# Mixture gates in halves, position products behind the first scores, and the residual scaled in PSUM

## What was changed

In the mixture, gates are made, copied, and passed through the leaky step in two halves in two banks; the first layer of the position MLP is one GpSimd operation instead of a product, its centring comes before the gates, and two filler products go. The first attention computes its masked keys in halves and its scores by sequence; the position rows of the second layer, the constant part of the residual and the centred weights come behind the scores, the centred weights in banks 6 and 7. The mask of the values and the second position gate move from VectorE to GpSimd. W1 and W3 are split as follows: high parts 0 to 3 on VectorE and 4 to 7 on ScalarE (before, number 3 on VectorE and the others on ScalarE), low parts 0 to 5 on GpSimd and 6 and 7 on VectorE (before 0 and 1 on VectorE). The second attention's first output products go ahead of its second half of values. In the expert loops the residual stays unscaled in its bank, the experts' weights are multiplied by the deviation instead, and the last operation scales the sum.

```diff
...
+    sp.dma_start(wqkv_sb[:], w_qkv).then_inc(d["wqkv"], 16)
...
-    sp.dma_start(wqkv_sb[:], w_qkv).then_inc(d["wqkv"], 16)
...
-    sp.dma_start(w13_sb[:, 0:E // 2, :], w13[:, 0:E // 2, :]).then_inc(d_w13[0], 16)
...
+    sp.dma_start(w13_sb[:, 0:E // 2, :], w13[:, 0:E // 2, :]).then_inc(d_w13[0], 16)
...
+    pe.wait_ge(s["made"], 3)
+    rel_center(0)
     warm(WARM["gates"], 7)
...
-    pe.matmul(ps[:, 5, 0:P], gates_sb[:, GATE:], xT, start=True, stop=True).then_inc(s["gate_mm"], 1)
-    pe.wait_ge(d["pair"], 16)
...
-    pe.wait_ge(s["made"], 3)
+    for half in range(2):
+        for i in range(2):
...
+            mm = pe.matmul(ps[:, 4 + half, i * P:(i + 1) * P], gates_sb[:, u * P:(u + 1) * P], xT, start=True, stop=True)
+        mm.then_inc(s["gate_mm"], 1)
+    pe.matmul(ps[:, 3, 0:P], gates_sb[:, GATE:], xT, start=True, stop=True).then_inc(s["gate_mm"], 1)
+    rel_spread(0)
...
-    rel_center(0)
-    warm(WARM["ups"], 7)
...
-    pe.matmul(ps[:, 3, 0:P], ups_sb[:, GATE:], xT, start=True, stop=True).then_inc(s["up_mm"], 1)
+    pe.matmul(ps[:, 0, P:2 * P], ups_sb[:, GATE:], xT, start=True, stop=True).then_inc(s["up_mm"], 1)
...
-    pe.matmul(ps[:, 5, 0:ROW_W], pair_at("position"), pair_at("rows"), start=True, stop=True).then_inc(s["rows_mm"], 1)
-    rel_spread(0)
+    pe.wait_ge(s["gate_s"], 3)
+    pe.wait_ge(d["pair"], 16)
+    pe.matmul(ps[:, 3, 0:ROW_W], pair_at("last_row"), pair_at("rows"), start=True, stop=True).then_inc(s["rows_mm"], 1)
...
+    pe.wait_ge(s["rows"], 1)
...
-    pe.wait_ge(s["rel_silu"], 1)
-    pe.wait_ge(d["main"], 16)
-    pe.matmul(ps[:, 1, 0:SEQ], main_at("rel_w1"), rel_c[:, 0, :], start=True, stop=True).then_inc(s["rel_in_mm"], 1)
...
-    rel_center(1)
-    pe.wait_ge(s["kj"], 1)
+    pe.wait_ge(s["rel_silu"], 1)
+    pe.wait_ge(d["main"], 16)
+    pe.matmul(ps[:, 1, 0:SEQ], main_at("rel_w1"), rel_c[:, 0, :], start=True, stop=True).then_inc(s["rel_in_mm"], 1)
     pe.wait_ge(s["qT_b"], 1)
-    for g in range(AG):
-        rows32 = slice(32 * g, 32 * g + 32)
-        for b in range(NB):
+    for b in range(NB):
+        pe.wait_ge(s["kj"], b // 2 + 1)
+        for g in range(AG):
+            rows32 = slice(32 * g, 32 * g + 32)
             mm = pe.matmul(ps[b * SEQ:(b + 1) * SEQ, 4 + g, 0:AJ * SEQ], qT_b[rows32, b * SEQ:(b + 1) * SEQ],
                            kj[rows32, b, :, :], start=True, stop=True)
     mm.then_inc(s["sb_mm"], 1)
...
-    pe.wait_ge(d["att"], 16)
-    pe.wait_ge(s["v_b"], 1)
-    pe.matmul(ps[:, 2, 0:D], att_at("wprojT"), center[:], start=True, stop=True).then_inc(s["wc_mm"], 1)
-    pe.wait_ge(d["woutT"], 16)
-    for hp in range(HP):
-        mm = pe.matmul(ps[:, (0, 3)[hp // 4], hp % 4 * D:(hp % 4 + 1) * D], woutT_sb[:, hp, :], center[:],
-                       start=True, stop=True)
-        if hp % 4 == 3:
-            mm.then_inc(s["wc_mm"], 1)
-        if hp == 1:
-            rel_spread(1)
+    def wout_center(first, last):
+        for hp in range(first, last):
+            mm = pe.matmul(ps[:, 6 + hp // 4, hp % 4 * D:(hp % 4 + 1) * D], woutT_sb[:, hp, :], center[:],
+                           start=True, stop=True)
+            if hp % 4 == 3:
+                mm.then_inc(s["wc_mm"], 1)
+    rel_center(1)
     pe.wait_ge(s["xT_b"], 1)
-    pe.wait_ge(s["wout_c"], 2)
     pe.matmul(ps[:, 0, 0:P], center[:], xT_b[:], start=True, stop=False)
     pe.matmul(ps[:, 3, 0:D], xT_b[:], center[:], start=True, stop=False)
-    pe.wait_ge(s["rel_silu"], 2)
+    pe.wait_ge(d["att"], 16)
+    pe.wait_ge(s["v_sb"], 1)
+    pe.matmul(ps[:, 2, 0:D], att_at("wprojT"), center[:], start=True, stop=True).then_inc(s["wc_mm"], 1)
+    rel_spread(1)
+    pe.wait_ge(d["woutT"], 16)
+    pe.wait_ge(s["b_sub"], 2)
+    wout_center(0, 6)
+    pe.wait_ge(s["rel_silu_late"], 1)
     pe.matmul(ps[:, 1, 0:CH], rel_c[:].rearrange("p b k -> p (b k)"), main_at("rel_w2"), start=True, stop=False)
-    pe.matmul(ps[:, 1, 0:CH], pair_at("position"), pair_at("b2"), start=False, stop=True).then_inc(s["rel_h_mm"], 1)
+    pe.matmul(ps[:, 1, 0:CH], pair_at("last_row"), pair_at("b2"), start=False, stop=True).then_inc(s["rel_h_mm"], 1)
...
-    pe.wait_ge(s["b_prob"], 1)
...
     for g in range(AG):
+        pe.wait_ge(s["b_prob"], g // 2 + 1)
         mm = pe.transpose(ps[:, 4 + g // 2, g % 2 * P:(g % 2 + 1) * P], prob[:, g * P:(g + 1) * P], ident[:])
...
-    pe.wait_ge(s["rel_bd"], 1)
-    bias_mm(0, 3)
+    wout_center(6, HP)
     pe.wait_ge(s["pT_b"], 2)
+    pe.wait_ge(s["v_b"], 1)
...
-    bias_mm(3, 6)
+    pe.wait_ge(s["rel_bd"], 1)
+    bias_mm(0, 3)
...
-    bias_mm(6, SEQ // NB).then_inc(s["bias_mm"], 1)
+    bias_mm(3, 6)
...
+    bias_mm(6, SEQ // NB).then_inc(s["bias_mm"], 1)
     pe.wait_ge(d["wq"], 16)
+    pe.wait_ge(s["wout_c"], 2)
...
-    def out_mm(i):
-        pe.wait_ge(s["oT"], 2 * i + 2)
-        for hp in range(4 * i, 4 * i + 4):
+    def out_mm(first, last):
+        pe.wait_ge(s["oT"], (1, 2, 4, 4)[first // 2])
+        for hp in range(first, last):
             mm = pe.matmul(ps[:, 0, 0:P], wout_c[:, hp, :], oT[:, hp, :], start=(hp == 0), stop=(hp == HP - 1))
...
-    query_squares(0)
     pe.wait_ge(s["kd"], 1)
     pe.transpose(ps[:, 7, 0:P], kd[:].rearrange("p a d -> p (a d)"), ident[:]).then_inc(s["kdT_mm"], 1)
+    query_squares(0)
...
-    pe.wait_ge(s["c_inv"], 2)
-    warm(1, 2)
-    pe.wait_ge(s["c_norm_high"], 1)
-    warm(1, 2)
+    out_mm(0, 2)
...
-    out_mm(0)
-    out_mm(1).then_inc(s["out_mm"], 1)
+    out_mm(2, 4)
+    out_mm(4, HP).then_inc(s["out_mm"], 1)
...
-            mm = pe.matmul(ps[:, 0, 0:P], *parts, start=False, stop=(e == E - 1 and f == FC - 1))
+            mm = pe.matmul(ps[:, 0, 0:P], *parts, start=False, stop=(e == E - 1 and f == FC - 1),
+                           skip_group_check=(l == 0))
...
-            pe.wait_ge(s["zT"], 1)
-            pe.transpose(ps[:, 0, 0:P], zT[0][:], ident[:]).then_inc(s["z0_mm"], 1)
...
+        pe.wait_ge(s["zT"], l + 1)
         if l == 0:
-            pe.wait_ge(s["z0_scaled"], 1)
-            pe.matmul(ps[:, 0, 0:P], z0_scaled[:], ident[:], start=True, stop=False)
...
-            pe.wait_ge(s["zT"], 2)
-            pe.matmul(ps[:, 0, 0:P], zT[1][:], ident[:], start=True, stop=False)
+            pe.matmul(ps[:, 0, 0:P], zT[:], ident[:], is_transpose=True, start=True, stop=False)
...
-    act.wait_ge(s["rel_in_mm"], 1)
-    copy(rel_a[:], ps[:, 1, 0:SEQ]).then_inc(s["rel_a"], 1)
...
+    for half in range(2):
+        act.wait_ge(s["gate_mm"], half + 1)
+        copy(gate_s[:, 2 * half:2 * half + 2, :].rearrange("p u t -> p (u t)"), ps[:, 4 + half, 0:2 * P]).then_inc(s["gate_s"], 1)
+    act.wait_ge(s["gate_mm"], 3)
+    copy(gate_s[:, PAIRS, :], ps[:, 3, 0:P]).then_inc(s["gate_s"], 1)
+    rel_tanh(0)
...
-    act.wait_ge(s["rel_in_mm"], 2)
-    act.activation(rel_a[:], ps[:, 1, 0:SEQ], ACT.Identity, bias=early_at("b1")).then_inc(s["rel_a"], 1)
+    act.wait_ge(s["vb_mm"], 1)
+    copy(v_sb[:], ps[:, 2, 0:P]).then_inc(s["v_sb"], 1)
+    act.wait_ge(s["rel_in_mm"], 1)
+    act.activation(rel_a[:], ps[:, 1, 0:SEQ], ACT.Identity, bias=early_at("b1")).then_inc(s["rel_a_late"], 1)
     rel_squares(1)
+    act.wait_ge(s["wc_mm"], 1)
+    copy(wproj_c[:], ps[:, 2, 0:D]).then_inc(s["wproj_c"], 1)
...
-    act.wait_ge(s["wc_mm"], 1)
-    copy(wproj_c[:], ps[:, 2, 0:D]).then_inc(s["wproj_c"], 1)
+    act.preload_act_table_set(LOG_SET)
+    act.wait_ge(s["pTb_mm"], 1)
+    copy(pT_b[:, 0:2, :].rearrange("p g t -> p (g t)"), ps[:, 4, 0:2 * P]).then_inc(s["pT_b"], 1)
...
-        copy(wout_c[:, 4 * c:4 * c + 4, :].rearrange("p c n -> p (c n)"), ps[:, (0, 3)[c], :]).then_inc(s["wout_c"], 1)
-    for e in range(HIGH_B):
-        split_hi(e)
-    act.wait_ge(s["pTb_mm"], 1)
-    copy(pT_b[:, 0:2, :].rearrange("p g t -> p (g t)"), ps[:, 4, 0:2 * P]).then_inc(s["pT_b"], 1)
-    act.preload_act_table_set(LOG_SET)
+        copy(wout_c[:, 4 * c:4 * c + 4, :].rearrange("p c n -> p (c n)"), ps[:, 6 + c, :]).then_inc(s["wout_c"], 1)
...
-        copy(zT[l][:], ps[:, 0, 0:P], scale=main_at("g_out") if l == 0 else 1.0).then_inc(s["zT"], 1)
+        if l == 0:
+            copy(ps[:, 0, 0:P], ps[:, 0, 0:P], scale=main_at("g_out")).then_inc(s["zT"], 1)
+        else:
+            copy(zT[:], ps[:, 0, 0:P]).then_inc(s["zT"], 1)
...
-            if l == 0 and e == 4:
-                act.wait_ge(s["z0_mm"], 1)
-                act.wait_ge(s["z_scale"], 1)
-                copy(z0_scaled[:], ps[:, 0, 0:D], scale=z_scale[:]).then_inc(s["z0_scaled"], 1)
...
+    pool.wait_ge(d["early"], 16)
+    pool.tensor_scalar(rel_a[:], early_at("pos"), early_at("w0"), early_at("b0"), ALU.mult, ALU.add).then_inc(s["rel_a"], 1)
...
-    half_rstd(1)
...
+    pool.wait_ge(s["v_sb"], 1)
+    pool.tensor_tensor(v_b[:].rearrange("p b g j d -> p (b g) j d"),
+                       v_sb[:].rearrange("p (n d) -> p n d", d=AD).unsqueeze(2).broadcast_to([P, NB * AG, AJ, AD]),
```

(159 more changed lines are left out.)

34 lines of the change are left out of this document (14 added, 20 removed).

## What the kernel has to compute

```python
# x: 32 sequences x 32 tokens x 128; 128 tokens on each core
y = mixture(x, cond)        # 2 of 8 experts + shared: (leaky(x Wg) * (x Wu)) Wd
a = attention(y)            # 16 heads of 8; softmax over the HEADS axis
c = x + a Wproj + b         # input of the second attention, by layer norm
o = ln((softmax(l2(q) l2(k) * 8 + position_bias + null_bias, causal) v) Wout) * g_out
z = o
for _ in range(2):          # the same expert layer twice: top 2 of 8
    n = rmsnorm(z) * norm_w
    z = z + sum_e w_e * (silu(n W1_e) * (n W3_e)) W2_e
return c + z
# position_bias: an MLP of two layers over positions, each layer norm + silu
```

## Where the time went without the edit

| what | value |
|---|---|
| median of 2 runs | 66.85 us (66.56 to 67.15) |
| the profiled execution | 65.85 us, span 63.7 us |
| TensorE, matmuls | 57.1 us busy, 90% |
| VectorE | 38.4 us, 60% |
| ScalarE | 35.0 us, 55% |
| GpSimd | 18.6 us, 29% |
| GpSimd, one product or difference on 128x512 (w_lo, x6) | 1268 ns in the mean |
| chain that ended last | TensorE 85%, ScalarE 6%, issue 2%, GpSimd 1%, VectorE 1% |

### Profiler output for the unedited kernel

The page is one execution under the profiler, slowest core; times in us unless marked ns, Lnnn a source line. Parts: engine busy times, 40 slices in busy tenths (PEclk is TensorE's granted clock), DMA queues, the critical chain, the costliest instruction groups (busy, mean ns, idle before and its releaser), DMA issues.

```text
span 63.7 us, 1661 instructions; the slowest of 8 cores (62.5 to 63.7 us)
## 1 busy us (share of the span) xinstructions
PE 57.1 (90%) x639; PEld 45.0 (71%) x641; DVE 38.4 (60%) x123; ACT 35.0 (55%) x95; POOL 18.6 (29%) x43
## 2 busy tenths in 40 slices
PE   4999999979996999879998979999998899999950
PEld 1354869966776779557434968888997888899940
DVE  0006557517796486589996127999930469998210
ACT  5202053414299977797666965779351477793200
POOL 4600004300778404849499317000000310000000
PEclk9999999999999999999999999999999999999999
DMA  0579999989999600000000000000000000000001
GB/s 0 94 136 322 288 343 345 293 288 341 330 298 329 268 26 0 0 15 5 0 0 0 10 0 0 0 0 0 0 0 0 0 0 0 10 0 0 0 0 41
DMA packets 2171, 6.02 MB, mean 95 GB/s; under 512 B 370, under 2 KB 1138, under 8 KB 1780
## 3 DMA queue, kind: packets, MB, share of 16 engines
q1 hardware_dynamic: 2164, 5.93, 30.7%
HBM read 5.86 MB, written 0.07 MB: 93 GB/s over the span
## 4 chain that ended last, share of the span: by engine, by line
PE 85%; ACT 6%; issue 2%; POOL 1%; DVE 1%
PE ps L281 13%; PE ps L544 11%; PE ps L509 7%; PE ps L512 6%; PE ps L515 6%; PE ps L528 4%; PE ps L458 3%; PE ps L420 3%; PE ps L367 2%; PE ps L334 2%; PE ps L449 1%; PE ps L326 1%; PE ps L307 1%; PE ps L537 1%; ACT oT L721 1%
## 5 line engine op out<-in xcount | busy, mean ns | idle before, releaser
L281 PE MATMUL ps<-const-bfloat16-1.0 128*128 128x512 bf16 x29 | 9.8, 478 | 1.0 <-PEq L1183 0.8
L735 ACT ACTIVATE tanh_f<-ps,st_half_t 128x256 f32<-128x256 f32 x16 | 7.1, 469 | 1.7 <-PE ps L515 1.5
L791 POOL TENSOR_TENSOR w_lo<-w_sb,w_hi 128x512 fp32r<-128x512 f32 x6 | 7.5, 1268 | 1.1 <-DVE w_hi L1058 1.1
L509 PE MATMUL ps<-w_hi,nT_hi 128*128 128x512 f32 x16 | 6.8, 423 | 0.9 <-ACT nT_hi L615 0.9
L1106 DVE SCALAR_TENSOR_TENSOR h_f<-ps,rt_w,a_f 128x256 f32<-128x256 f32 x16 | 6.9, 473 | 0.0
L281 PEld LDWEIGHTS ps<-const-bfloat16-1.0 128*128 128x128 bf16 x31 | 3.4, 122 | 4.9 <-issue 3.2
L512 PE MATMUL ps<-w_lo,nT_hi 128*128 128x512 f32 x16 | 6.5, 404 | 0.0
L515 PE MATMUL ps<-w_hi,nT_lo 128*128 128x512 f32 x16 | 6.0, 396 | 0.0
L615 ACT ACTIVATE hT_f<-ps 128x512 f32<-128x512 f32 (+1 forms) x8 | 4.4, 544 | 2.9 <-PE ps L528 1.9
L1101 DVE SCALAR_TENSOR_TENSOR a_f<-tanh_f,ps 128x256 f32<-128x256 f32 x16 | 5.9, 409 | 0.0
L845 POOL TENSOR_TENSOR st_half_t<-st_ms,power 128x1 f32<-128x1 f32 x2 | 1.1, 552 | 13.3 <-DVE st_ms L1089 10.9
(11 more groups left out here) (224 smaller groups left out, 119.3 us busy)
## 6 DMA issues: line engine op xcount, KB each, us to landing
w_sb<-in_w SPq DMA_DIRECT2D x3, 1024.0 KB, 13.7
woutT_sb<-in_w_outT SPq DMA_DIRECT2D x1, 512.0 KB, 7.5
wq_sb<-in_w_q SPq DMA_DIRECT2D x1, 512.0 KB, 11.9
gates_sb<-in_gates SPq DMA_DIRECT2D x1, 320.0 KB, 4.7
ups_sb<-in_ups SPq DMA_DIRECT2D x1, 320.0 KB, 4.8
downs_sb<-in_downs SPq DMA_DIRECT2D x1, 320.0 KB, 6.2
wqkv_sb<-in_w_qkv SPq DMA_DIRECT2D x1, 192.0 KB, 6.2
att_sb<-in_att SPq DMA_DIRECT2D x1, 192.0 KB, 6.0
```

The lines of the kernel that those rows point to most:

```text
L281: pe.matmul(ps[:, bank, :], ones[:, 0:P], ones, start=True, stop=True)
L509: pe.matmul(ps[:, GU_BANKS[e], :], nT_hi[:], w13_hi[:, e, :], start=True, stop=False)
L735: act.activation(tanh_f[:, e, :], ps[:, GU_BANKS[e], 0:F], ACT.Tanh, scale=st[l]["half_t"][:]).then_inc(s["tanh_f"], 1)
L791: pool.tensor_tensor(w13_lo[:, e, :], w13_sb[:, e, :], w13_hi[:, e, :].bitcast(F32), ALU.subtract).then_inc(s["w13_lo_late"], 1)
```

## A guess before measuring

TensorE was taken to bound the kernel, with 85% of the chain that ended last. Gains summed to 2.8 us, less perhaps 0.2 for small new waits, giving 64.2 us, between 63.2 and 65.5.

## Measured

Slower: a run takes 5.8% more time than it did.

The changed kernel takes 69.92 us in the median of 11 runs (69.81 to 70.21), the kernel before 67.15 us in 10 runs on the same chips; the ratio is 1.058, with a 95% interval of 1.0532 to 1.0627. The forecast was 64.2 us.

A forecast was written before the change was run, and what follows sets the result against it.

The forecast's parts named there:

- The mixture: Mixture's down products: in halves, with position work ahead, they run between VectorE's products, ending near 11.9 instead of 13.25: about 1.3 us.
- The first scores: First attention: position rows' centring moves behind the scores, first half of masked keys ready earlier: about 0.5 us.
- The turning of the first softmax: First attention: banks 6 and 7 and the position gate on GpSimd remove most of a 0.7 us wait; net 0.5 us.
- The wait that was named: First softmax: TensorE turns it at 20.87, held by the centred weights' banks, though VectorE normalised it at 20.15.
- The second attention stays a VectorE chain and passes the gain on: Second attention: no gain of its own; earlier gains carry through, output products starting 0.4 us earlier.
- The output products: End of second attention: they start 0.4 us earlier, but ScalarE's table load ends at 36.51, so 0.2 us counts.
- The expert loops: Expert loop: loses its residual product, 0.22 us, and a residual transpose, about half that; longer GpSimd chain fits its slack.
- Slower: Whole kernel: the outcome that the change makes it slower, given chance 0.03.

## Looking back

### Why the prediction was wrong

The change was forecast to save 2.6 us, from 66.85 to 64.2 us, and it came out at 69.92 us, 5.8% slower. The main cause is TensorE's clock. The change leaves TensorE idle for two stretches of 0.8 us around the first scores of the second attention; when work resumes, the granted clock falls from 1.0 to 0.50, for about 7 us (30.6 to 37.4 us on core 0). In that stretch stand the second scores, the projection products behind them and eleven filler products; the fillers alone went from 2.57 to 4.49 us, and since TensorE works in order they held the attention's values back from 34.4 to 37.9 us. With six filler products put into the two gaps, and nothing else changed, the clock stayed at 1.0 and the kernel took 66.67 us, 3.25 us less. Both gaps come from the new order: VectorE casts a weight ahead of writing the keys (1.22 us), and it reads the first squares behind the keys and not ahead of them, so that ScalarE's input of the second squares is late. With the cast moved back and no filler, the first gap closed and the clock still fell on every core, for less time on part of them (68.84 us). So in the profiles the clock is 0.50 behind the idle time on all eight cores of the changed kernel and on seven of eight with the centring alone moved, and 1.0 where the idle time was filled.

The second cause is the start. The centring of the position rows was moved into the run of fillers, and one filler was taken away. On five of eight cores the gate products then ran wholly or partly at half rate (1.35 to 1.71 us for eight, against 0.89 us), and the mixture's output came at 13.4 to 14.0 us, later than before (12.1 to 13.3). With the centring behind the fillers the gate products ran at full rate (275 to 276 ns each in the median) on all 32 cores of four profiles; with it ahead, wholly or partly at half rate (421 ns each on core 0 of the changed kernel) on 12 of 24. With both mended, gaps filled and centring behind, the kernel took 65.65 us, another 1.0 us less.

Step by step:

- The mixture was to end 1.3 us earlier. The rearrangement does that where the gates run at full rate: on the cores that reach it early the output comes at 11.2 to 11.4 us, against 12.05 us on the earliest core before, so 0.6 to 0.8 us, and 1.0 us in the profile with the gaps filled. On the slowest core the start eats it up. The term was a little large, and it was summed as if every core started at full rate.
- The first scores were to gain 0.5 us more. From the mixture's output to the end of the first scores it went from 2.82 to 2.26 us: right.
- The turning of the first softmax was to gain another 0.5 us by freeing the banks; from the mixture's output it gained 0.68 us in all, so 0.12 us in this step. The wait that was named did go: TensorE turned 0.72 us after VectorE had normalised, and now 0.15 us after. But the normalised values themselves come only 0.11 us earlier, counted from the mixture's output, though the scores come 0.56 us earlier. ScalarE now copies the projection weights ahead of the exponentials, which start 0.79 us after VectorE begins the subtraction ahead of them and not 0.45 us; and the normalising in halves takes 0.81 us and not 0.69. The step counted the wait and not what the new order puts ahead of it. This is read from the timelines; no run put that copy back.
- "The second attention stays a VectorE chain and passes the gain on": this is the step that failed, twice. It passes nothing on even at full clock: from the mixture's output to the first expert products' input takes 24.53 us, before 23.46, and counted from the turning of the first softmax 17.59 us, before 15.86. Bias products of 0.47 and 0.41 us now stand ahead of the key and query products (put back: 0.23 us gained), VectorE's cast ahead of the keys took 1.22 us (moved: 0.36 us gained together with two fillers fewer), and the squares behind the keys put the second squares 1.47 us behind the start of the first scores, before 0.97 us (read from the timelines, not tested). And the step did not count what those delays do to the granted clock, which fell behind them.
- The output products were to give 0.2 us, held only by ScalarE's table load of 1.28 us. They gave nothing: from the start of the attention's values to the expert input it takes 4.05 us, before 3.89. The first output products now run ahead of the second half of the values, which starts 1.77 us behind the first half and not 1.39 (read from the traces, not tested).
- The expert loops were to gain 0.33 us; they gained 0.5 us (26.97 to 26.48 us from the first expert products' input to the end), 0.40 of it in the first loop, where the residual product and its transpose are gone. That step was right, and a little small.
- Slower had a chance of 3%, and the sum has no term for the granted clock. The clock fell to 0.50 in the second attention, where other engines were late; in the mixture PEclk reads 9 in every slice, and the loss at the start shows in the durations alone (421 against 275 ns for a gate product). What parts 69.92 us from the forecast is 3.25 us from the fall, about 1 us at the start, and gains that did not come.

At full clock on both sides the account closes: with both mended the slowest core's mixture ends 0.44 us earlier (12.83 against 13.27 us), the loops win 0.5 us, 1.07 us is lost between them, and the spans are 63.8 and 63.7 us. The rest is clock.

### What to carry to other kernels

A fixed number of filler products is not a fixed time: here eleven took 2.57 us at a granted clock of 1.0 and 4.49 us where it was 0.50 until 37.4, and there they were the wait itself, with the values behind them ready at 34.43 and started at 37.90. When a change moves work of other engines ahead of an operand of TensorE, count the new idle time of TensorE and not only the delay: here two gaps of 0.8 us cost 3.25 us through the clock, and the cast that made the first of them, moved away together with two fillers, only 0.36 us at full clock. And small products had better not break the run of fillers ahead of the first real work: with the centring in it the gate products ran wholly or partly at half rate on 12 of 24 cores, with the centring behind it on none of 32. When a freed wait is to give time, look at what the new order puts ahead of the next operand on every engine: one copy on ScalarE took 0.34 us of what the freed banks gave (read from the timelines).

### What the hardware showed

The same idle pattern does not give the same clock on every core: in one execution of the kernel with only the centring moved, seven cores fell and one did not, 24.53 us against 26.1 to 28.5 us for the same stretch. The clock falls in the kernel before too: in 17 of the 20 executions taken beside the experiments one to three of its cores show a mean granted clock of 0.948 to 0.974. In all 22 executions of the four kernels with fillers in the gaps no core is below 0.996. Where in the kernel before the clock falls is open, as the profile of it holds no such core. So a profile of one core at full clock is no proof that the fall is gone.

The granted clock in the records reads 1.00 at the start, when products run at half rate: the changed kernel's gate products start 0.21 us apart on core 0 and 0.11 us apart on core 4, under the same 1.00. At the start the durations tell the rate, the row doesn't. Before the change, too, the five fillers ahead of the gates took 1.20 us on one core and 1.92 us on another.

VectorE's cast of 128x512 took 0.42 us before, in a pause of GpSimd, and 1.22 us in the changed kernel, while GpSimd worked on its subtractions; GpSimd's own operation went from 1268 to 1330 ns in the mean. The cast, begun at 27.07, ends at 28.29, some 0.2 us behind the end of GpSimd's first subtraction (a third of 4.10 us from 26.72). The next cast, beside the same subtractions at 29.04, took only 0.66 us. No run here took the subtractions away alone, so it is not shown that they are the cause of the 0.80 us.
